# A decoder layer on one core: whole head pairs, x read once, k ahead of q, smaller norm transfers, and 34 identity transposes at the start

## What was changed

x is read once, straight into x2b, which later holds the biased x2, instead of twice (x_in for the transposes, x_res for the residual). Of the norms, 8 rows in each of four transfers are stored a batch in place of all 128 rows in one. The distances of a pair of heads are issued whole. k is projected and loaded ahead of q. For the first batch the first head's stack rows are loaded by themselves, then the norms, then the other heads, and the first norm store is issued by ScalarE. TensorE begins with 26 transposes of the identity into o_ps ahead of the first transposes of x, and 8 more behind them. The loops of TensorE and SyncE over the middle batches are unrolled.

The diff, cut to its core:

```diff
-TOP_AT = (slice(0, 3, 2), slice(0, 2))
-REST_AT = (slice(1, 2), slice(2, 3))
+TOP_AT = (slice(0, 2), slice(0, 3, 2))
+REST_AT = (slice(2, 3), slice(1, 2))
...
-            sp.dma_start(x_in[:], x_rows[:, 0:T, :]).then_inc(x_in_ld, 16)
+            sp.dma_start(x2b[:, 0:T, :], x_rows[:, 0:T, :]).then_inc(x_in_ld[0], 16)
...
-            def norms_out(pb):
+            def norms_out(pb, c):
                 sp.wait_ge(norm1, pb + 1)
                 sp.wait_ge(norm_rest, pb + 1)
-                sp.dma_start(norm_dram[bass.ds(pb, 1)].rearrange("a p i s -> p (a i) s"), n_piece[:].bitcast(F32)).then_inc(norm_st, 16)
+                for w in range(2):
+                    at = 64 * c + 32 * w
+                    sp.dma_start(norm_dram[bass.ds(pb, 1), w, c * HC:(c + 1) * HC].rearrange("a h i s -> (a h) i s"),
+                                 n_piece[at:at + HC].bitcast(F32)).then_inc(norm_st, 16)
...
-            def residual(b, first=False):
-                if not first:
-                    sp.wait_ge(added, past(4 * b - 2))
-                sp.dma_start(x_res[:], x_rows[:, bass.ds(T * b, T), :]).then_inc(x_res_ld, 16)
...
-            top_out(0, 2)
-            norms_out_first()
-            load(0, 0, True)
-            load(0, 1, True)
-            norms_back(0, 0, 1)
-            rest_out(0, 2)
-            top_out(0, 3)
-            rest_out(0, 3)
-            norms_out_second()
+            load(0, 0, True, slice(0, 1), stack_first)
+            load(0, 1, True, slice(0, 1), stack_first)
+            norms_back(0, 0, 32)
+            load(0, 0, True, slice(1, QUAD))
+            load(0, 1, True, slice(1, QUAD))
+            for u in range(2, 4):
+                top_out(0, u)
+                rest_out(0, u)
+            norms_out(0, 1)
...
-            def distances_az(b, p, first=False):
+            def distances(b, p, first=False):
...
-                if not first:
-                    pe.wait_ge(exp_done, SCORES * b + 3 * p - 1)
+                if not (first and p == 0):
+                    pe.wait_ge(exp_done, SCORES * b + 3 * p)
                 product(z_ps[:, 2 * P:4 * P], p, 1, 1).then_inc(z_half, 1)
                 for h in range(2):
                     product(s_ps[0][:, h * S:(h + 1) * S], p, h, 3).then_inc(a_mm, 1)
-                pe.wait_ge(z_half, HC * b + p + 1)
-                product(z_ps[:, 0:2 * P], p, 0, 1).then_inc(z_mm, 1)
-
-            def distances_b(b, p, first=False):
-
-                if not first:
-                    pe.wait_ge(exp_done, SCORES * b + 3 * p)
                 for h in range(2):
                     product(s_ps[1][:, h * S:h * S + 3 * P], p, h, 2)
                 for h in range(2):
                     product(s_ps[1][:, h * S + 3 * P:(h + 1) * S], p, h, 0).then_inc(b_mm, 1)
+                pe.wait_ge(z_half, HC * b + p + 1)
+                product(z_ps[:, 0:2 * P], p, 0, 1).then_inc(z_mm, 1)
...
+            def warmed(times):
+                for _ in range(times):
+                    tr(o_ps[:, 0:P], ident[:], ident[:])
+
             pe.wait_ge(const_pool, 1)
+            warmed(26)
             x_transposed(0, 0, False)
             x_transposed(0, 1, False)
+            warmed(8)
             pe.wait_ge(w_parts, 1)
...
             ctx_transposed(0, 1, True, True)
-            context_gram(0, 0)
...
-            distances_az(0, 0, first=True)
+            distances(0, 0, True)
+            context_gram(0, 0)
+            distances(0, 1, True)
             context_gram(0, 1)
-            distances_b(0, 0, first=True)
             context_gram(0, 2)
-            distances_az(0, 1)
+            distances(0, 2, True)
...
+            act.wait_ge(norm_rest_first, 1)
+            for w in range(2):
+                act.dma_start(norm_dram[0, w, 0:HC], n_piece[32 * w:32 * w + HC].bitcast(F32)).then_inc(norm_st, 16)
...
-            dve.wait_ge(gamma_in, 16)
             dve.wait_ge(const_pool, 1)
...
-            w_rest("wq", 1)
+            w_rest("wk", 1)
             x_split(0, 0)
             x_split(0, 1)
-            w_rest("wk", 2)
+            w_rest("wq", 2)
+            norm_weights()
```

More of the change, by code:

```diff
@@ L166, in decoder_layer @@
         ffn_in = sem("ffn_in")
-        x_in_ld = sem("x_in_ld")
+        x_in_ld = [sem(f"x_in_ld{b}") for b in range(B)]
         c_in_ld = sem("c_in_ld")
-        x_res_ld = sem("x_res_ld")
         piece_st = [sem(f"piece_st{u}") for u in range(4)]
@@ L300, in rest_out, with load @@
                              piece[:, u, 1:2, :].bitcast(F32)).then_inc(piece_st[u], 16)
-            def load(pb, u, first):
-                side, c = u % 2, u // 2
+            def load(pb, u, first, heads=slice(0, QUAD), landed=None):
+                c = u // 2
                 if not first:
@@ L309, in load @@
                 sp.wait_ge(piece_st[u], 32 * (pb + 1))
-                stack = (q_stack, k_stack)[side]
+                stack = (k_stack, q_stack)[u % 2]
                 src = piece_dram[cell_of(pb, u)].rearrange("a i (d z h) s -> z (a i d) h s", z=2, h=QUAD)
                 for z in range(2):
[L313 to L325, removed]
-            def norms_out(pb):
+                    sp.dma_start(stack[HALF * z:HALF * z + NORM, c * QUAD + heads.start:c * QUAD + heads.stop, :].bitcast(F32),
+                                 src[z][:, heads, :]).then_inc(landed or stack_ld[c], 16)
@@ new lines, in norms_back @@
+            def norms_back(pb, c, stored=64):
+                sp.wait_ge(norm_st, 64 * pb + stored)
+                src = norm_dram[bass.ds(pb, 1)].rearrange("a w (c z h) i s -> w c z i (a h) s", c=C, z=2)
+                for w, stack in enumerate((k_stack, q_stack)):
+                    for z in range(2):
+                        at = HALF * z + NORM + 2 * (1 - w)
+                        sp.dma_start(stack[at:at + 2, c * QUAD:(c + 1) * QUAD, :].bitcast(F32), src[w, c, z]).then_inc(norm_ld[c], 16)
@@ L352, in context_in, with rows_in @@
+            def rows_in(b):
+                sp.dma_start(x2b[:, T * b:T * b + T, :], x_rows[:, T * b:T * b + T, :]).then_inc(x_in_ld[b], 16)
             def context_in(n):
@@ L354, in context_in, with stacks @@
                 sp.dma_start(c_in[:], ctx_rows[:, bass.ds(T * n, T), :]).then_inc(c_in_ld, 16)
-            def stacks(pb, more=True, second=False):
+            def stacks(pb, more=True):
                 for u in range(2):
@@ L362, in stacks @@
                 load(pb, 1, False)
-                residual(pb - 1, second)
-                if more:
-                    rows_in(pb)
                 for u in range(2, 4):
@@ L368, in stacks @@
                     rest_out(pb, u)
-                norms_out(pb)
+                norms_out(pb, 0)
+                norms_out(pb, 1)
                 norms_back(pb, 0)
@@ L373, in stacks @@
                 norms_back(pb, 1)
-            rows_in(0)
+                if more:
+                    rows_in(pb + 1)
+            rows_in(1)
             for u in range(2):
@@ L390, in _ @@
             norms_back(0, 1)
-            stacks(1, second=True)
-            with sp.Fori(2, B - 1) as pb:
+            stacks(1)
+            for pb in range(2, B - 1):
                 context_in(pb - 1)
@@ L424, in project @@
                     pe.wait_ge(x_parts, 2 * pb + 2)
[L425 to L428, removed]
+                elif c == 1 and not alone:
+                    pe.wait_ge(squared, 4 * pb + u)
+                    pe.wait_ge(rest_dve, 4 * pb + u)
+                name = ("wk", "wq")[side]
                 n = 0
@@ L473, in ctx_transposed @@
                 if first:
-                    pe.wait_ge(v_act, 2 - c)
-                elif c == 1:
+                    pe.wait_ge(v_act, c + 1)
+                elif c == 0:
                     pe.wait_ge(added, past(4 * n))
@@ L508, in distances_az @@
                     pe.wait_ge(norm_ld[c], 64 * (b + 1))
-                    pe.wait_ge(stack_ld[c], 64 * (b + 1))
-                if not first:
-                    pe.wait_ge(exp_done, SCORES * b + 3 * p - 1)
+                    pe.wait_ge(*((stack_first, 64) if first and p == 0 else (stack_ld[c], 64 * (b + 1))))
+                elif first and p == 1:
+                    pe.wait_ge(stack_ld[0], 64)
+                if not (first and p == 0):
+                    pe.wait_ge(exp_done, SCORES * b + 3 * p)
                 product(z_ps[:, 2 * P:4 * P], p, 1, 1).then_inc(z_half, 1)
@@ L585, in period @@
                 if scores:
[L586 to L590, removed]
+                    distances(n, 0)
+                attend(n - 1, 3)
                 if scores:
                     values(n, 0)
-                    distances_az(n, 1)
+                    distances(n, 1)
                     values(n, 1)
-                    distances_b(n, 1)
                 project_out(n - 1, 0, scores)
                 if scores:
-                    distances_az(n, 2)
+                    distances(n, 2)
                 project_out(n - 1, 1, scores)
```

(114 more changed lines are left out.)

181 lines of the change are left out of this document (74 added, 107 removed).

## The program it belongs to

```python
# 1: attention with 16 heads of depth 16; scores are exp of a scaled squared distance
qh, kh, vh = heads(x @ Wq), heads(x @ Wk), heads(x @ Wv)
dist = max(sum(qh*qh) - 2 * qh @ kh.T + sum(kh*kh).T, 0)
scores = where(triu(ones, k=1), exp(-gamma * SCALE * dist), 0)   # strictly above the diagonal
x = layernorm(x + (scores @ vh) @ Wo)
# 2: linear attention against a context c of the same shape
x = layernorm(x + (tril(c @ c.T)) @ x)
# 3: a 256x256 layer whose input and weight are quantised to fp8 by their largest value
x = layernorm(x + fake_fp8(x) @ fake_fp8(weight).T + bias)
```

## Baseline

| | before |
|---|---|
| median of 3 executions | 279.05 us |
| the profiled execution's time | 283.07 us |
| its span | 281.3 us |
| TensorE busy | 220.8 us (79%) |
| VectorE busy | 160.2 us (57%) |
| ScalarE busy | 140.0 us (50%) |
| GpSimd busy | 97.9 us (35%) |
| DMA | 37.95 MB, mean 135 GB/s |

### Profiler output for the unedited kernel

The page is one execution under the profiler, slowest core; times in us unless marked ns, Lnnn a source line. Parts: engine busy times, 40 slices in busy tenths (PEclk is TensorE's granted clock), DMA queues, the critical chain, the costliest instruction groups (busy, mean ns, idle before and its releaser), DMA issues.

```text
span 281.3 us, 4080 instructions
## 1 busy us (share of the span) xinstructions
PE 220.8 (79%) x1351; PEld 132.9 (47%) x1351; DVE 160.2 (57%) x335; ACT 140.0 (50%) x225; POOL 97.9 (35%) x182
## 2 busy tenths in 40 slices
PE   1487696897199969999999999995899858479420
PEld 1356263542057544646755565662374546244210
DVE  0644527455224674792497586369159262666992
ACT  3364167964256666626678663768162300050145
POOL 4000024536413073364453255628338410220232
PEclk9999779997779998999999999999589985759855
DMA  5779995599494049959606996922000000000025
GB/s 167 268 299 209 252 200 157 160 178 346 144 196 83 0 164 244 302 196 190 121 0 230 189 312 179 166 67 75 0 2 0 0 0 2 0 0 0 1 102 197
DMA packets 19863, 37.95 MB, mean 135 GB/s; under 512 B 1736, under 2 KB 11336, under 8 KB 18312
## 3 DMA queue, kind: packets, MB, share of 16 engines
q1 hardware_dynamic: 18760, 36.71, 49.2%
q10 hardware_dynamic: 1088, 1.05, 1.1%
HBM read 20.85 MB, written 16.78 MB: 134 GB/s over the span
## 4 chain that ended last, share of the span: by engine, by line
PE 60%; DVE 14%; DMA 10%; issue 6%; POOL 4%; ACT 3%; SPq 1%; POOLq 0%; ACTq 0%; DVEq 0%
PE o_ps L540 12%; PE m_ps L571 9%; PE m_ps L495 6%; PE m_ps L554 5%; PE s_ps L502 5%; PE m_ps L432 5%; DMA k_stack<-norm_dram 4%; DMA norm_dram<-n_piece 4%; PE z_ps L502 4%; PE m_ps L465 3%; PE s_ps L432 2%; PE s_ps L729 2%; POOL e_sb L1301 2%; DVE y L1243 2%; PE m_ps L580 2%
## 5 line engine op out<-in xcount | busy, mean ns | idle before, releaser
L1001 DVE TENSOR_SCALAR e_sb<-e_sb,clamp_hi,clamp_lo 128x1280 f32<-128x1280 f32 x64 | 59.4, 953 | 48.1 <-ACT e_sb L803 47.6
L1301 POOL TENSOR_SCALAR_AFFINE_SELECT e_sb<-e_sb 128x384 f32<-128x384 f32 x64 | 44.3, 692 | 92.8 <-DVE e_sb L1001 92.8
L540 PE MATMUL o_ps<-e_sb,v_sb 128*32 128x128 f32 (+3 forms) x512 | 45.9, 481 | 7.5 <-POOL e_sb L1304 5.6
L795 ACT ACTIVATE e_sb<-s_ps 128x1024 f32<-128x1024 f32 x32 | 33.2, 1037 | 22.4 <-PE s_ps L502 20.0
L803 ACT ACTIVATE e_sb<-s_ps 128x1024 f32<-128x1024 f32 x32 | 33.1, 1034 | 19.9 <-PE s_ps L502 19.8
L502 PE MATMUL s_ps<-q_stack,k_stack 52*128 52x512 f32 (+2 forms) x192 | 36.9, 383 | 0.0
L502 PE MATMUL z_ps<-q_stack,k_stack 52*128 52x256 f32 x64 | 25.8, 403 | 8.9 <-DMA k_stack<-norm_dram 7.6
L571 PE MATMUL m_ps<-x,gram 128*128 128x256 f32 x80 | 24.8, 468 | 4.2 <-DVE x L1057 3.4
L540 PEld LDWEIGHTS o_ps<-e_sb,v_sb 128*32 128x32 f32 x512 | 14.3, 115 | 27.8 <-issue 14.5
L502 PEld LDWEIGHTS s_ps<-q_stack,k_stack 52*128 52x128 f32 x192 | 20.2, 195 | 13.5 <-ACT e_sb L795 5.1
L502 PEld LDWEIGHTS z_ps<-q_stack,k_stack 52*128 52x128 f32 x64 | 12.5, 196 | 25.3 <-issue 18.0
(11 more groups left out here) (153 smaller groups left out, 348.7 us busy)
## 6 DMA issues: line engine op xcount, KB each, us to landing
piece_dram<-piece SPq DMA_DIRECT2D x16, 512.0 KB, 3.5
q_stack<-piece_dram SPq DMA_DIRECT2D x16, 384.0 KB, 6.0
k_stack<-piece_dram SPq DMA_DIRECT2D x16, 384.0 KB, 8.7
piece_dram<-piece SPq DMA_DIRECT2D x16, 256.0 KB, 6.3
x_in<-in_x SPq DMA_DIRECT2D x4, 512.0 KB, 9.7
c_in<-in_ctx SPq DMA_DIRECT2D x4, 512.0 KB, 11.2
x_res<-in_x SPq DMA_DIRECT2D x4, 512.0 KB, 9.9
out_x<-x2b SPq DMA_DIRECT2D x8, 256.0 KB, 2.1
```

The lines of the kernel that those rows point to most:

```text
L540: last = mm(o_ps[32 * q:32 * q + 32, 0:w], v_sb[:, j, head(n), :], e_sb[:, slot, KEY_AT[j]:KEY_AT[j] + w], start=(g % 2 == 0 and j == 3), ...
L795: act_fn(e_sb[:, slot:slot + 2, 0:S], s_ps[0][:].rearrange("p (h s) -> p h s", h=2), ACT.Exp).then_inc(exp_done, 1)
L1001: nc.vector.tensor_scalar(e, e, clamp_hi[:, head(h):head(h) + 1], clamp_lo[:, head(h):head(h) + 1], ALU.min, ALU.max).then_inc(clamped, 1)
L1301: g.affine_select(out=blocks, in_=blocks, compare_op=ALU.is_gt, fill=0.0, base=0, pattern=[[0, 3], [-1, P]], channel_multiplier=1)
```

## Timing with the edit

Run time went down by 2.8%.

With the change the kernel takes 273.49 us, the median of 10 executions (271.44 to 277.29). The kernel before, executed beside it, takes 282.34 us, the median of 10 (278.94 to 287.7). The ratio is 0.972, with a 95% interval of 0.966 to 0.977: faster by 2.8%. The profiled execution took 272.23 us, with a span of 270.4 us in place of 281.3.

A forecast was written before the change was run, and what follows sets the result against it. Up to 77 us the norms' way through DRAM was taken to bound the kernel, later TensorE. Terms 2 + 1 + 3 + 4 = 10, less some 1 us, were given as 9 to 12 us off, or 268 us, range 260 to 277.

The forecast's parts named there:

- Faster projections and no wait for gamma: At the start, identity transposes shrink the 6.29 us projection chain by some 2 us; VectorE not waiting for gamma brings about 1.
- Norms behind one head in place of four: First batch's norm loads, 9.70 us, become 3 to 4: a gain of 6, some 3 going to later context products.
- The second batch's norm store: Fewer bytes and no second read of x in its queue take 4 us off its 8.69 us.
- The steady part: Later, with TensorE bounding, only reordered work and no gain; some 1 us lost to whole pairs waiting for three exponentials.
- The strongest way to no gain: Whole pairs and earlier linear attention make TensorE wait a microsecond or more in each of some 24 steady pairs: 284 us.

## Looking back

### Why the prediction was right in its total and wrong in its parts

The forecast was 268 us from 279.05, with a range of 260 to 277: 11 us less. Measured were 273.49 us beside 282.34: 8.9 us less. The time is in the range and the direction is right. The sum behind it is not. Its terms, 2 + 1 + 3 + 4 less 1, come to 9 us, and the 268 us take 11 off. Of these terms the 6 us of an earlier start hardly reached the second batch (0.9 us), while 4.8 us between the two profiles came from the last scored period, where none was forecast. So the total came out near by luck.

- **The main cause.** Two things make the measured 8.9 us. One is the way of a batch's norms through DRAM: in the kernel before, both loads of x and the store of 128 rows stood in the queue in front of it, the second batch's norm store took 8.69 us, and the batch began at 77.11 us; after, with 8 rows in each of four transfers and the one load of x behind them, 3.1 us and 70.73 us. The other is the last scored period, 35.19 us in place of 40.02, with the context products earlier in TensorE's order and whole pairs. The kernel before with only small norm stores, x loaded behind the norms and the last period's context products earlier took 276.87 us in place of 283.43: 6.6 of the 9.9 us by which that 283.43 lies above the kernel after, or, by the ratios to the same executions (0.991 and 0.981), about half. With the early products alone it took 281.10 us, so the norms and x are worth 4.2 us. In the kernel after, the context products put back alone cost 4.2 us. The two sum to 8.4 us, but the same early products brought at most 2.3 us to the kernel before, so their worth hangs on the rest of the arrangement.

- **Faster projections and no wait for gamma, 3 us together.** The mechanism and the size were right: the first projections begin at 10.07 us in place of 11.46, and take 0.40 us each in place of 0.63. The worth was wrong. Without the 34 identity transposes the kernel took 272.03 us against 273.49 with them, no difference beyond the spread. They hold x's own transposes until 7.37 us, though x was there at 5.7 us in the kernel before, and without them the projections begin at 8.94 us: a delay of 1.1 us, for pieces that are stored 1.2 us sooner. The Trainium skill, "TensorE: Matmul & The Clock Gate", section "What's actually happening", gives TensorE 1.2 GHz when cold and 2.4 GHz when warm. The matmul durations of 0.63 and 0.40 us agree in direction. The faster matmuls were bought here at a place where the next stage waited for DMA.

- **Norms behind one head in place of four, 6 us, of which 3 go to the context products.** With the 3 us above, this made 9 us at the first distances; measured 6.9, as TensorE reached them at 27.30 us without a wait for the norms. That 6 of the 9 stay and can be added to the end is the step that failed. By the time TensorE transposed the second batch's x, 1.7 us were left: 2.0 us went to a context product, less than the 3 foreseen, and 2.64 us to a wait that the prediction did not have, for the stack rows of the other heads, now loaded behind the norms. At the second batch's norm store 0.9 us were left (64.43 us in place of 65.30). The kernel before with the three edits named above began its first batch at 34.01 us and its second at 72.55; the kernel after with only its identity transposes left out began them at 28.42 and 72.65. A start 5.6 us earlier was worth nothing there.

- **The second batch's norm store, 4 us off.** Mis-sized: it shrank from 8.69 to 3.1 us, 5.6 off, of which 2 us may be chance (5.3 us in the kernel without identity transposes). Of its two reasons, fewer bytes and the second read of x gone from the queue, the queue was the larger: with the store made small alone, the kernel before took 281.14 us in place of 282.01, and the third batch's small store still took 11.4 us from its first issue, behind 1 MB of x. With only the stores made large again, the kernel after took 275.13 us in place of 273.49. The prediction also missed that the one read of x that is left moves behind the norms (it is issued at 72.41 us). The Trainium skill, "DMA: Bandwidth & Descriptors", section "Queues, rings and completion order", says that descriptors are consumed in ring order on each DMA engine. This case agrees: issued from 113.3 us on both times, the third batch's 128 KB had landed at 124.7 us in the kernel before with small stores alone, x ahead of them, and at 118.8 us once x stood behind.

- **The steady part, nothing but 1 us lost to whole pairs.** From the second batch's distances to the fourth's 1.6 us were lost (98.31 to 99.91 us), close to it. But the last scored period was not seen as a case of its own. It has no projections to fill TensorE's waits, so there the order counts. Putting the two context products one pair later again in that period alone brought the kernel from 273.49 to 277.64 us, and the period from 35.19 to 38.07. Whole pairs gained there: 38.07 against 40.02 us with late products in both (at granted clocks of 0.91 and 0.87), 33.56 against 36.09 with early products and a granted clock of 1.00 in both. These pairs of kernels differ in more than the pairs (the order of VectorE and ScalarE, k before q, x read once), so the 2 to 2.5 us belong to the arrangement and are not shown to be the whole pairs' own.

- **The strongest way to no gain**, a microsecond of wait in each steady pair, did not come: 1.6 us in 16 pairs.

What stays open: which part of the change makes the 3.4 us between 276.87 us, with the three edits, and 273.49 us, and how much of the 4.8 us of the last period is the clock. The kernel before showed a granted clock of 0.50 from 198 to 206 us, two of the kernels measured here stayed at 1.00, and the kernel before with early products fell although its wait was shorter. One profile of each doesn't say how often that happens.

### What to carry to other kernels

A gain at a kernel's start is worth what is left of it at the next point where the work waits for something else. Follow it to the second such wait before it is added to the sum; here 6.9 us became 1.7 within 12 us and 0.9 at the next norm store. A small transfer that the next stage waits for costs what is queued in front of it: issue bulk loads that nobody waits for yet behind it, and only then make it smaller. The last turn of a software pipeline has lost its fillers, so its order is to be looked at by itself.

### What the runs showed of the hardware that was not expected

The granted clock of a stretch does not tell all of TensorE's speed. In the kernel before, the window from 10 to 20 us reads 1.00, yet its projection matmuls took 0.63 us up to 15.4 us and 0.40 us after that, with starts 0.43 and 0.23 us apart.

```profile
10.00:20.00 10.00, 8.54 (x28) 5.89 (x28) 4.37 (x7) 4.02 (x7) 0.00 (x0) 1.00 0.71 256
```

At a kernel's start the durations of equal matmuls are to be read, not that column.

The same program also differed by microseconds in how long its transfers took: the 128 KB norm store of the second batch was on its way for 3.1 us in the kernel after and for 5.3 us (64.03 to 69.34 us) in the kernel without identity transposes, which issues the same transfers ahead of it.
